# Masking the wide score blocks inside VectorE's maximum instructions, and moving the maxima's split and part of the expert choice to GpSimd

**Trace summary.** One profiled execution on the slowest core, in us unless ns is written; L12 is line 12 of the kernel. 1 busy time (PEld: TensorE's weight loads), 2 busy tenths in 40 slices (PEclk: granted clock), 3 DMA queues, 4 the chain that ended last, 5 costly groups with the idle time before them and its releaser, 6 DMA issues.

```text
span 222.9 us, 4917 instructions
## 1 busy us (share of the span) xinstructions
PE 189.6 (85%) x1610; PEld 139.7 (63%) x1610; DVE 172.6 (77%) x456; ACT 146.7 (66%) x277; POOL 94.0 (42%) x177
## 2 busy tenths in 40 slices
PE   0650979899799999999999998779969989999992
PEld 0330657667567777777777784457847858787871
DVE  5559796976788989989899995237777688787781
ACT  8373315767567676776776868865947976777661
POOL 8429901895546647466475566721111000000000
PEclk9999988999999999999999999999979999999999
DMA  3387303032331331322312300100000010010011
GB/s 79 92 256 229 94 23 92 12 105 68 82 102 45 93 92 47 104 62 76 97 42 80 88 4 4 29 6 24 4 1 0 3 49 0 0 47 0 0 49 47
DMA packets 23735, 12.97 MB, mean 58 GB/s; under 512 B 4696, under 2 KB 23400, under 8 KB 23712
## 3 DMA queue, kind: packets, MB, share of 16 engines
q1 hardware_dynamic: 23616, 12.65, 20.5%
q0 software_dynamic: 96, 0.03, 0.1%
HBM read 3.86 MB, written 1.05 MB: 22 GB/s over the span
## 4 chain that ended last, share of the span: by engine, by line
PE 55%; DVE 18%; issue 10%; ACT 6%; SPq 5%; DMA 3%; POOL 2%; DVEq 0%; ACTq 0%; POOLq 0%
DVE sb_mx L754 6%; PE psum L942 6%; PE psum L903 4%; PE psum L924 3%; PE psum L860 3%; PE psum L863 3%; PE psum L861 3%; PE psum L843 3%; PE psum L844 3%; PE psum L845 3%; PE psum L852 3%; DMA sb_x<-in_x 2%; PE psum L910 2%; PE psum L900 2%; PE psum L945 2%
## 5 line engine op out<-in xcount | busy, mean ns | idle before, releaser
L754 DVE TENSOR_REDUCE sb_mx<-psum 128x2 f32<-128x512 f32 (+1 forms) x96 | 62.9, 679 | 9.7 <-PE psum L910 5.9
L565 ACT ACTIVATE sb_probs<-psum 128x512 f32<-128x512 f32 x96 | 55.6, 604 | 19.1 <-PE psum L924 18.0
L420 POOL TENSOR_SCALAR_AFFINE_SELECT sb_probs<-sb_probs 128x256 f32<-128x256 f32 (+1 forms) x96 | 45.0, 483 | 36.9 <-ACT sb_probs L565 36.3
L645 DVE TENSOR_TENSOR sb_probs<-sb_probs,psum 128x512 f32<-128x512 f32 x32 | 21.9, 684 | 11.1 <-ACT sb_probs L509 10.8
L509 ACT ACTIVATE sb_probs<-psum 128x512 f32<-128x512 f32 x36 | 21.5, 599 | 13.2 <-PE psum L845 13.1
L903 PE MATMUL psum<-sb_qk_op 96*128 96x256 bf16 x128 | 26.0, 286 | 0.0
L900 PE MATMUL psum<-sb_fut,sb_id_b 128*128 128x256 bf16 x64 | 18.4, 287 | 8.4 <-issue 6.9
L924 PE MATMUL psum<-sb_qk_op 128*128 128x256 bf16 x128 | 24.4, 272 | 0.9 <-ACT sb_probs L565 0.7
L652 DVE TENSOR_TENSOR sb_hid_l<-sb_probs,sb_hid_h 128x512 fp32r<-128x512 f32 x36 | 24.7, 686 | 0.3
L515 ACT CAST sb_hid_h<-sb_probs 128x512 fp32r<-128x512 f32 x36 | 22.2, 616 | 2.9 <-DVE sb_probs L645 2.9
L942 PE MATMUL psum<-sb_probs,sb_v_op 128*32 128x256 f32 x256 | 20.5, 391 | 0.8 <-ACT sb_o_raw L540 0.8
(11 more groups left out here) (113 smaller groups left out, 402.0 us busy)
## 6 DMA issues: line engine op xcount, KB each, us to landing
sb_qk_op<-sb_qk SPq DMA_DIRECT2D x96, 64.0 KB
sb_ctx<-in_ctx_t SPq DMA_DIRECT2D x8, 128.0 KB, 2.3
sb_num<-sb_o_raw SPq DMA_DIRECT2D x8, 128.0 KB, 2.1
out<-sb_o_raw SPq DMA_DIRECT2D x4, 256.0 KB, 2.3
sb_x<-in_x SPq DMA_DIRECT2D x3, 256.0 KB, 5.8
sb_probs<-in_rup_t SPq DMA_DIRECT2D x1, 512.0 KB, 5.8
sb_probs<-in_rdown SPq DMA_DIRECT2D x1, 512.0 KB, 6.2
sb_x<-in_x SPq DMA_DIRECT2D x2, 128.0 KB, 2.4
```

Of the source, the lines that this page charges most:

```text
L420: nc.gpsimd.affine_select(out=v, in_=v, compare_op=ALU.is_ge, fill=0.0, base=0, pattern=[[0, v.shape[1]], [1, P]], channel_multiplier=-1). ...
L565: nc.scalar.activation(probs[g][:, u * BANK:(u + 1) * BANK], psum[:, BANK_S + n % SB, :], ACT.Exp, scale=float(DH) ** -0.5).then_inc(s_exp, 1)
L645: nc.vector.tensor_tensor(hid[buf[k]], gel[buf[k]], psum[:, 3 + k % 2, :], ALU.mult)\
L754: nc.vector.tensor_reduce(dst, src, AX, ALU.max).then_inc(m_max, 1)
```

**Old kernel.**

| | before |
|---|---|
| time, median of 3 runs | 224.78 us (224.47 to 225.42) |
| the profiled execution's own time | 224.78 us |
| its span in the profile | 222.9 us |
| TensorE matmul busy | 189.6 us, 85% |
| VectorE busy | 172.6 us, 77% |
| ScalarE busy | 146.7 us, 66% |
| GpSimd busy | 94.0 us, 42% |
| the chain that ended last, by engine | PE 55%, DVE 18%, issue 10%, ACT 6% |

**Reference program.**

```python
A = einsum('bhqd,bhkd->bhqk', q, k) / sqrt(Dh)
A = where(causal, A, -inf)
w = softmax(A, axis=-1)
x = x + einsum('bhqk,bhkd->bhqd', w, v) @ Wo.T + bo      # q from layernorm(x), k and v from ctx
...
probs = softmax(xt @ router_w.T)                         # xt = layernorm(x)
topk_p, topk_i = top_k(probs, 4)
gate = zeros.at[rows, topk_i].add(topk_p)
act = gelu(xt @ routed_up) * gate
x = x + gelu(xt @ shared_up) @ shared_down + act @ routed_down
```

**Patch.** In wide units TensorE no longer writes the mask. VectorE instead runs, for each head, one `tensor_tensor_reduce`: it adds a 256-column tile of zeros and mask to the scores in PSUM, scales the sum by -1, writes it as bf16 to a rotating buffer, and keeps the row's minimum, which is the negated maximum. Narrow units keep their mask matmul and negate in the reduction. A turn therefore has 20 maximum instructions instead of 12. The split of the maxima moves from VectorE to GpSimd, behind its select of the previous unit. In the choice of experts the four largest logits are replaced by a filler, one exponential is taken of both forms, and GpSimd subtracts them and scales the difference. New semaphore names and two adapted waits are left out below.

```diff
@@ -98,7 +98,10 @@
         id_b = sb("id_b", [P, P], BF16)
-        fut = sb("fut", [P, P], BF16)
+        fut_w = sb("fut_w", [P, S], BF16)
+        fut = fut_w[:, P:S]
+        masked = sb("masked", [P, 8, S], BF16)
         spr_b = sb("spr_b", [3 * NR, NCH - 1, P], BF16)
@@ -160,13 +163,14 @@
         top = sb("top", [P, QB, 8], F32)
-        top_i = sb("top_i", [P, QB, 8], U32)
-        lgm = sb("lgm", [P, QB, NR], F32)
-        ex = sb("ex", [P, QB, NR], F32)
+        FILL, NONE = 4, -3.0e38
+        lgs = sb("lgs", [P, QB, 2, NR + FILL], F32)
+        top4 = sb("top4", [P, QB, 8], F32)
+        lgm = sb("lgm", [P, QB, 2, NR], F32)
+        ex = sb("ex", [P, QB, 2, NR], F32)
         exs = sb("exs", [P, QB], F32)
         rexs = sb("rexs", [P, QB], F32)
-        is_top = sb("is_top", [P, QB, NR, TOPK], F32)
-        chosen = sb("chosen", [P, QB, NR], F32)
         gsel = sb("gsel", [P, QB, NR], F32)
@@ -243,6 +249,10 @@
             return isinstance(turn.at, int) and turn.at == NB + 1
+        def maxima_done(c, t):
+            return count(20 * c + 5 * (t // 3) + 2 * (t % 3))
@@ -284,7 +294,7 @@
         users = {
-            BANK_A: [("qk", 0, qk_less, 2, 2), ("router", 4, r_step, RSTEPS, 5), ("v", 1, v_read, 1, 1), ("gates", 4, gt_read, 1, 2)],
+            BANK_A: [("qk", 0, qk_less, 2, 2), ("router", 4, r_step, RSTEPS, 3), ("v", 1, v_read, 1, 1), ("gates", 4, gt_read, 1, 2)],
             BANK_B: [("max1", 2, mt_read, 2, 2), ("xn2", 4, xh_done, 1, 1), ("max0", 1, mt_read, 2, 1), ("rden", 3, att_done, 1, 1),
@@ -394,6 +404,9 @@
             nc.gpsimd.memset(ones_b[:, :], 1.0).then_inc(ones_set, 1)
+            nc.gpsimd.memset(fut_w[:, 0:P], 0.0).then_inc(fut_zero, 1)
+            nc.gpsimd.memset(lgs[:, :, :, NR:], NONE).then_inc(fill_set, 1)
+            nc.gpsimd.memset(top4[:, :, TOPK:], NONE).then_inc(fill_set, 1)
             nc.gpsimd.memset(rden_h[:, :], 0.0).then_inc(pads_set, 1)
@@ -433,8 +446,24 @@
+            def split_maxima(c, side, half):
+                heads = slice(half * H // 2, (half + 1) * H // 2)
+                m = mx[side][:, :, heads]
+                high, low = (m_parts[half][:, :, n, :] for n in range(2))
+                pool.wait_ge(m_max, maxima_done(c, UNITS // 2 * (half + 1)))
+                pool.wait_ge(mt_ps, count(2 * c - 1 + half))
+                nc.gpsimd.tensor_copy(high, m).then_inc(m_split, 1)
+                pool.wait_ge(m_split, count(4 * c + 2 * half + 1))
+                nc.gpsimd.tensor_tensor(low, m, high, ALU.subtract).then_inc(m_split, 1)
             def turn_of(turn):
                 for t in range(UNITS):
+                    c = turn.batch(1)
+                    if t == 6 and c is not None:
+                        split_maxima(c, turn.side(1), 0)
+                    c = turn.batch(2)
+                    if t == 0 and c is not None:
+                        split_maxima(c, turn.side(2), 1)
                     c = turn.batch(4)
@@ -445,8 +474,13 @@
                         pool.wait_ge(r_step, count(RSTEPS * (c + 1)))
+                        nc.gpsimd.tensor_tensor(gsel[:, :, :], ex[:, :, 0, :], ex[:, :, 1, :], ALU.subtract).then_inc(g_step, 1)
+                        pool.wait_ge(g_step, count(3 * c + 1))
+                        nc.gpsimd.tensor_tensor(gate[:, :, :], gsel[:, :, :], rexs[:, :].unsqueeze(2).to_broadcast([P, QB, NR]),
+                                                ALU.mult).then_inc(g_step, 1)
+                        pool.wait_ge(g_step, count(3 * c + 2))
                         nc.gpsimd.tensor_copy(g_parts[:, :, 0, :], gate[:, :, :]).then_inc(g_step, 1)
-                        pool.wait_ge(g_step, count(c + 1))
+                        pool.wait_ge(g_step, count(3 * c + 3))
                         nc.gpsimd.tensor_tensor(g_parts[:, :, 1, :], gate[:, :, :], g_parts[:, :, 0, :].bitcast(F32), ALU.subtract)\
@@ -584,9 +618,10 @@
                     c = turn.batch(4)
-                    if t == 7 and c is not None:
-                        act.wait_ge(r_step, count(RSTEPS * c + 5))
-                        nc.scalar.activation(ex[:, :, :], lgm[:, :, :], ACT.Exp).then_inc(r_exp, 1)
+                    if t == 8 and c is not None:
+                        act.wait_ge(r_step, count(RSTEPS * c + 7))
+                        act.wait_ge(g_step, count(3 * c))
+                        nc.scalar.activation(ex[:, :, :, :], lgm[:, :, :, :], ACT.Exp).then_inc(r_exp, 1)
                     c = turn.batch(1)
@@ -683,16 +718,6 @@
-            def split_maxima(c, side, half):
-                heads = slice(half * H // 2, (half + 1) * H // 2)
-                m = mx[side][:, :, heads]
-                high, low = (m_parts[half][:, :, n, :] for n in range(2))
-                dve.wait_ge(m_max, count(UNITS * c + UNITS // 2 * (half + 1)))
-                dve.wait_ge(mt_ps, count(2 * c - 1 + half))
-                nc.vector.tensor_scalar(high, m, -1.0, None, ALU.mult).then_inc(m_split, 1)
-                dve.wait_ge(m_split, count(4 * c + 2 * half + 1))
-                nc.vector.scalar_tensor_tensor(low, m, -1.0, high, ALU.mult, ALU.subtract).then_inc(m_split, 1)
             def choose(c, t):
@@ -703,29 +728,24 @@
                         nc.vector.max(top[:, a, :], lg[:, a, :]).then_inc(r_step, 1)
+                    nc.vector.tensor_copy(lgs[:, :, 0, 0:NR], lg).then_inc(r_step, 1)
                     after(2)
-                    for a in range(QB):
-                        nc.vector.max_index(top_i[:, a, :], top[:, a, :], lg[:, a, :]).then_inc(r_step, 1)
-                    nc.vector.tensor_tensor(lgm[:, :, :], lg, top[:, :, 0:1].to_broadcast([P, QB, NR]), ALU.subtract)\
-                        .then_inc(r_step, 1)
+                    nc.vector.tensor_copy(top4[:, :, 0:TOPK], top[:, :, 0:TOPK]).then_inc(r_step, 1)
                 if t == 7:
                     after(4)
-                    nc.vector.tensor_tensor(
-                        is_top[:, :, :, :], exno[:, :].unsqueeze(1).unsqueeze(3).to_broadcast([P, QB, NR, TOPK]),
-                        top_i[:, :, 0:TOPK].unsqueeze(2).to_broadcast([P, QB, NR, TOPK]), ALU.is_equal).then_inc(r_step, 1)
-                if t == 8:
+                    if c == 0:
+                        dve.wait_ge(fill_set, 2)
+                    for a in range(QB):
+                        nc.vector.match_replace(lgs[:, a, 1, :], top4[:, a, :], lgs[:, a, 0, :], NONE).then_inc(r_step, 1)
                     after(6)
-                    nc.vector.tensor_reduce(chosen[:, :, :], is_top[:, :, :, :], AX, ALU.add).then_inc(r_step, 1)
+                    nc.vector.tensor_tensor(lgm[:, :, :, :], lgs[:, :, :, 0:NR],
+                                            top[:, :, 0:1].unsqueeze(3).to_broadcast([P, QB, 2, NR]), ALU.subtract).then_inc(r_step, 1)
+                if t == 9:
                     dve.wait_ge(r_exp, count(c + 1))
-                    nc.vector.tensor_reduce(exs[:, :], ex[:, :, :], AX, ALU.add).then_inc(r_step, 1)
-                if t == 9:
+                    dve.wait_ge(g_step, count(3 * c))
+                    nc.vector.tensor_reduce(exs[:, :], ex[:, :, 0, :], AX, ALU.add).then_inc(r_step, 1)
                     after(8)
                     nc.vector.reciprocal(rexs[:, :], exs[:, :]).then_inc(r_step, 1)
-                    nc.vector.tensor_tensor(gsel[:, :, :], ex[:, :, :], chosen[:, :, :], ALU.mult).then_inc(r_step, 1)
-                    after(10)
-                    nc.vector.tensor_tensor(gate[:, :, :], gsel[:, :, :], rexs[:, :].unsqueeze(2).to_broadcast([P, QB, NR]),
-                                            ALU.mult).then_inc(r_step, 1)
@@ -745,15 +765,22 @@
                         dve.wait_ge(m_ps, count(UNITS * c + t + 1))
+                        if t == 0:
+                            dve.wait_ge(m_split, count(4 * (c - 1)))
                         if u < 2:
-                            src = psum[:, BANK_M + t % MB, :].rearrange("p (j k) -> p j k", j=2)
-                            dst = mx[turn.side(1)][:, 1, J * g + 2 * u:J * g + 2 * u + 2]
+                            if (c, t) == (0, 0):
+                                dve.wait_ge(fut_zero, 1)
+                                dve.wait_ge(c_in, 16 * 9)
+                            dve.wait_ge(m_max, maxima_done(c, t - 2) if t >= 2 else maxima_done(c - 1, UNITS + t - 2))
+                            for n in range(2):
+                                h = J * g + 2 * u + n
+                                nc.vector.tensor_tensor_reduce(masked[:, 2 * (t % 4) + n, :], psum[:, BANK_M + t % MB, S * n:S * n + S],
+                                                               fut_w[:, :], -1.0, 3.0e38, ALU.add, ALU.min,
+                                                               mx[turn.side(1)][:, 1, h:h + 1]).then_inc(m_max, 1)
                         else:
...
                             dst = mx[turn.side(1)][:, 0, J * g:J * g + J]
```

(17 more changed lines are left out.)

**After the run.** The kernel now needs 3.8% more time.

The changed kernel takes 232.22 us (four runs, 231.53 to 232.45), the kernel before 224.62 us (four runs, 222.44 to 225.42) in the same comparison. The ratio is 1.0384, 95% interval 1.0335 to 1.0434: slower by 3.8%, outside the forecast range of 217.0 to 230.0 us.

What follows compares the result with a forecast made beforehand. TensorE and VectorE together were taken to set the pace while the maxima are found. Of TensorE's 7 us saved about 3 us would reach the end, as VectorE gets only about 2 us lighter: 221.8 us, range 217.0 to 230.0.

Steps and rivals of the forecast that it cites:

- No engine alone sets the pace: While the maxima are found, TensorE is busy 19.67 and VectorE 18.98 of 20 us; one's saving needs the other.
- The mask matmuls: TensorE loses 64 mask matmuls of 256 columns, each worth 0.11 us of queue: 7.0 us, about 3 reaching the end.
- The new instruction: VectorE's masked maximum over 256 columns with two operands, put at 0.422 us; 128 of them replace 64 reductions of 0.681 us.
- VectorE comes out 2 us lower: VectorE's total work over masked maxima, split and choice of experts: about 2 us less, with fewer waits on its own results.
- The masked maxima: On VectorE, 64 reductions traded for 128 two-operand instructions: 64 x (2 x 0.422 - 0.681) = +10.4 us.
- the split was put at -9.8 us: The splits of the maxima leave VectorE: 16 x (0.349 + 0.261) = -9.8 us of its work.
- the choice was put at -3 us: VectorE's choice of experts loses two searches, comparison, sum and two products, gains two replacements and two copies: estimated -3 us.
- The split on GpSimd: Behind the selects in GpSimd's in-order queue, it may delay TensorE some 0.3 us a half, up to 4.8 us.
- The tail of expert chunks: The expert chunks at the kernel's end were claimed to be untouched by the change, at no cost or gain.
- The strongest way to the other side: VectorE's new instruction takes 0.55 us, adding 26.8 us less 12.8 us: about 233 us; slower in general had chance 0.28.

**Why the prediction was wrong.**

The main cause of the slowdown is the order of GpSimd's queue in one turn. The split of the maxima was put on GpSimd behind additions of the output bias of 1.3 us each, which run in turn 2 alone. VectorE had the maxima ready at 44.52 and 53.75 us, the splits began at 47.29 and 56.02 us, and TensorE stood idle for 3.23 and 2.03 us. Behind the first of these waits it ran at the lower of its two clocks (granted 0.50 from 48.40 to 51.70 us). Turn 2 is the third round of the pipeline; measured between two of ScalarE's copies of the maxima, it took 19.77 us where it had taken 12.99 us. With the same instructions and only the four additions at other units of that turn, the stretch took 13.18 us, TensorE's two waits were 1.01 and 0.94 us, and the kernel took 225.45 us, 1.0014 times the kernel before (0.9944 to 1.0084), instead of 232.22 us, 1.0384 times. The split moved by itself, without the mask and the choice, took 231.06 us, 1.0263 times; with the additions moved as well 225.67 us, 1.0078 times. One run leaves something open: with the split put back on VectorE and the rest of the change kept, one execution took 225.79 us, with turn 2 as short as before, but three took 230.07 to 232.67 us at a lower granted clock (0.969 to 0.978 against 0.997), and what lowers the clock there was not found.

Of the 6.8 us, not all is waiting for the queue. In the changed kernel turn 2 also begins with slow matmuls: pairs over 256 columns that take 0.38 us from 41.56 us on take 0.63 us up to there, as they do at the lower clock, though the profile shows a granted clock of 1.00 for the stretch (window, length, busy times of PE, PEld, DVE, ACT and POOL, granted clock, DMA share, GB/s):

```profile
37.20:41.15 3.95, 3.95 (x19) 2.88 (x18) 1.39 (x5) 1.91 (x5) 0.62 (x2) 1.00 0.10 27
```

This stands ahead of the turn's first addition at 42.24 us, so the additions don't cause it. It accounts for 1.7 us (41.63 - 37.13 = 4.50 us from the first mark to GpSimd's third select of the turn, before 39.73 - 36.97 = 2.76 us). The kernel with only the split moved had no such beginning and still lost 5.4 us there, and with the additions moved as well it got 4.8 us back. So about 5 us is the size of the cause, and its exact share is open. That the changed kernel gained 6.8 us by the moved additions is more than this: between the two traces 1.2 us lie ahead of turn 2 and 1.5 us behind the last copy, beside the slow beginning, and no run shows that these belong to the order of the queue.

Point by point:

- **No engine alone sets the pace, so a saving counts only as far as the others keep up.** Right, and stronger than said. Over 60 us of the later turns TensorE fell from 59.28 to 55.75 us busy, VectorE from 55.51 to 53.17 us, and a turn got shorter by only 0.11 us, from 14.59 to 14.48 us.
- **The mask matmuls are worth 7.0 us, of which 3 reach the end.** The sum was right as work and wrong as time. Over those 60 us, 4.1 turns, TensorE's busy time fell by 3.53 us, which is 6.8 us for eight turns. Moving the mask alone gave 224.38 against 224.53 us (ratio 1.0049, 1.0000 to 1.0097): nothing reaches the end. In the changed kernel 1.2 us came back over the turns behind turn 2, but with mask and split moved together; no run gives that to the mask alone.
- **The new instruction costs 0.422 us, VectorE comes out 2 us lower.** The instruction was right, 0.418 us, and the sum came out near, 169.4 against 172.6 us, but by terms that were each too large and cancelled. The masked maxima were put at +10.4 us, and moving the mask alone raised VectorE's busy time by 4.2 us (176.8 us); the split was put at -9.8 us, and moving it alone gave -7.0 us (165.6 us); the choice was put at -3 us, and against the changed kernel with the old choice (171.1 us) it gave -1.7 us. One reason is in the trace: 128 x 0.418 us is 53.5 us, but the masked maxima keep VectorE busy for 47.6 us, as they overlap. The accumulator read behind each, 0.082 us, was not foreseen; it overlaps with the next instruction, as the masked ones start 0.34 us apart.
- **The split on GpSimd holds TensorE up by some 0.3 us a half, at most 4.8 us in all.** This is the step that failed. GpSimd's share of busy time, 12.44 of 20 us in a late turn, was taken as room, and one late turn was taken for all. In the later turns the wait of TensorE for the split was up to 1.0 us; in turn 2 it was 3.23 and 2.03 us. Over the whole kernel TensorE's idle time ahead of these transposes rose from 3.6 to 11.5 us, by 7.9 us where at most 4.8 were allowed for, and the low clock came on top. The rows that the prediction read did not show the bias add, but the code has it at units 2, 5, 8 and 11 of turn 2, the second and the last one directly ahead of the two splits.
- **The tail of expert chunks is untouched.** Wrong, by some 2 us. The choice of experts for the last batches stands among the chunks. With the old choice put back the last copy of maxima stands at the same 142.53 us and the rest takes 86.07 instead of 88.17 us. Traces that ran the tail near full clock say the same: 84.51 us with the old choice (the mask alone moved), and 86.47 and 86.63 us with the new one.
- **The strongest way to the other side was a new instruction of 0.55 us, giving 233 us.** The time came out near that by chance, for another reason: the instruction was 0.418 us.

From before to after, the spans add up: +0.2 us up to turn 2, +6.8 in turn 2, -1.2 in the turns that follow, +2.1 behind the last maxima, 7.8 us in sum (222.9 to 230.7 us; parts rounded).

**What to carry to other kernels.**

Work that is moved to an engine "with room" takes a place in an in-order queue, and what counts is what stands ahead of it when its input is ready, in every turn and above all in those with one-time work; look there before you look at the busy share. Put work that can wait (here a bias add that is first needed a turn later) where that engine is idle anyway, and short links of a chain between engines ahead of it. A matmul taken from an engine that shares the pace with others may be worth nothing, as the 64 mask matmuls here: try it alone first.

**What the runs showed that was not expected.**

- The two parts lengthen a turn when each is made alone and shorten it when made together: 14.59 us before, 14.72 us with the mask alone, 14.84 us with the split alone (adds moved, from 72.56 to 87.40 and on to 102.24), 14.48 us with both (14.49 us with the old choice of experts as well, but 14.88 us with mask and choice moved and the split on VectorE). With both, VectorE is relieved as it gets the longer maxima. Why each alone is slower than before was not tested.
- A fall of TensorE's clock in the tail carries its own cost, and one trace has none. The tail behind the last copy took 86.0 to 86.1 us in four traces with the old choice and a mean granted clock of 0.96 to 0.98 there, and 84.51 us in one at 1.00, with the same instructions.
